# Self and cross attention: row maxima from 48-row stacks on the two halves of the array; split and division on GpSimd

### What does this kernel compute?

```
q, k, v = qkv split into heads
attn = softmax(einsum('bnhd,bmhd->bhnm', q, k) * SCALE)
sa = einsum('bhnm,bmhd->bnhd', attn, v)
x = x + gate_sa * (sa @ sa_proj_w + sa_proj_b)
...
attn_c = softmax(where(context_mask, -inf, einsum('bnhd,bshd->bhns', qc, kc) * SCALE))
ca = einsum('bhns,bshd->bnhd', attn_c, vc)
```

### Which lines change?

The six-row order of the parts in the stacks is permuted, so that rows 3 to 5 of each dimension are the products first x first, first x second and second x first. Stage a of the two attentions uses only these three: 48 rows plus the mask row. They lie in two new buffers, at partitions 0 and 64. The queries are there twice; of the keys, the first 1024 lie at partition 0 and the rest at partition 64. A pair of stage a matmuls then takes the lower and the upper half of the array (`tile_position`), one with keys of each half. Stage b still uses the full stack. The split of the negated maxima into two bf16 parts and the division by the sums of exponentials go from VectorE to GpSimd; o_sum and o_rec have two slots. The candidates of the top-16 stage share memory with the weights of cross attention, and semaphores are reused between stages.

```diff
-Q_ROWS = ((0, 3, 0), (3, 2, 1), (5, 1, 2))
-K_ROWS = ((0, 3, 0), (3, 2, 0), (5, 1, 0))
+Q_PARTS = (2, 1, 0, 0, 0, 1)
+K_PARTS = (0, 1, 2, 0, 1, 0)
+SHORT = 3 * D
+SHORT_ROWS = SHORT + 1
+TILE_ROWS = 64
+KEYS = TOK // 2
...
+        q_short = sb("q_short", [P, 2, TOK], BF16)
+        k_short = sb("k_short", [P, 2, KEYS], BF16)
...
-                        for at, times, part in Q_ROWS if dst is q_dram else K_ROWS:
-                            src = part_b[:, j % 2, part:part + (1 if dst is q_dram else times), 0:n]
-                            if dst is q_dram and times > 1:
-                                src = src.to_broadcast([P, times, n])
-                            sp.dma_start(rows[:, at:at + times, :], src).then_inc(put[j % 2], 16)
+                        part = part_b[:, j % 2, :, 0:n]
+                        if dst is q_dram:
+                            sp.dma_start(rows[:, 0:1, :], part[:, 2:3, :]).then_inc(put[j % 2], 16)
+                            sp.dma_start(rows[:, 1:6:4, :], part[:, 1:2, :].to_broadcast([P, 2, n])).then_inc(put[j % 2], 16)
+                            sp.dma_start(rows[:, 2:5, :], part[:, 0:1, :].to_broadcast([P, 3, n])).then_inc(put[j % 2], 16)
+                        else:
+                            sp.dma_start(rows[:, 0:3, :], part[:, 0:3, :]).then_inc(put[j % 2], 16)
+                            sp.dma_start(rows[:, 3:5, :], part[:, 0:2, :]).then_inc(put[j % 2], 16)
+                            sp.dma_start(rows[:, 5:6, :], part[:, 0:1, :]).then_inc(put[j % 2], 16)
...
+        def load_short(sp, h, slot, nk, loaded):
+
+            rows = bass.ds(h * D, D)
+            for half in range(2):
+                at = half * TILE_ROWS
+                keys = slice(half * KEYS, min(nk, (half + 1) * KEYS))
+                sp.dma_start(q_short[at:at + SHORT, slot, :], q_dram[rows, 3:6, :]
+                             ).then_inc(loaded[slot], 16)
+                sp.dma_start(k_short[at:at + SHORT, slot, 0:keys.stop - keys.start],
+                             k_dram[rows, 3:6, keys]).then_inc(loaded[slot], 16)
...
+                    load_short(sp, 0, 0, nk, loaded)
                     load_stack(sp, 0, 0, nk, loaded)
...
+                            load_short(sp, h + 1, 1 - e, nk, loaded)
                             load_stack(sp, h + 1, 1 - e, nk, loaded)
...
+                    def split_maxima(h, e, c):
+                        g = NQC * h + c
+                        pool.wait_ge(neg_ok, g + 1)
+                        wait(pool, mT_ok, g)
+                        pool.sem_inc(passed, 1)
+                        nc.gpsimd.tensor_copy(max_parts[:, 0:QT], neg_max[:, 0:QT]).then_inc(part_ok, 1)
+                        pool.wait_ge(part_ok, g + 1)
+                        nc.gpsimd.tensor_tensor(max_parts[:, QT:2 * QT], neg_max[:, 0:QT], max_parts[:, 0:QT], ALU.subtract
+                                                ).then_inc(parts_ok, 1)
+
+                    def divide(h, e, c):
+                        here = slice((c % 2) * QT, (c % 2 + 1) * QT)
+                        pool.wait_ge(inverse, NQC * h + c + 1)
+                        nc.gpsimd.tensor_tensor(tok[:, c * QT:(c + 1) * QT, bass.ds(h * D, D)], o_sum[:, here, 0:D],
+                                                o_rec[:, here, :].to_broadcast([P, QT, D]), ALU.mult).then_inc(o_step, 1)
...
-                            pe.wait_ge(loaded[e], 16 * (h - e) + 32)
+                            pe.wait_ge(loaded[e], 48 * (h - e) + 96)
                             if mask and isinstance(h, int) and h == 0:
-                                pe.wait_ge(mask_in, 32)
+                                pe.wait_ge(mask_in, 96)
 
                         wait(pe, a_read, n - 1)
                         i = a // 2
                         lo, hi = halves[a % 2]
                         bank = 2 * (a % 2)
                         q = c * QC + i * P
-                        for k0 in range(lo, hi, 512):
-                            w = min(512, hi - k0)
-                            last = nc.tensor.matmul(ps[:, bank + (k0 - lo) // 512, 0:w], q_stack[0:A_ROWS, e, q:q + P],
-                                                    k_stack[0:A_ROWS, e, k0:k0 + w], start=True, stop=True)
+                        k0 = 512 * (a % 2)
+                        for half in (1, 0):
+                            w = min(512, nk - half * KEYS - k0)
+                            at = half * TILE_ROWS
+                            last = nc.tensor.matmul(ps[:, bank + half, 0:w], q_short[at:at + SHORT_ROWS, e, q:q + P],
+                                                    k_short[at:at + SHORT_ROWS, e, k0:k0 + w], start=True, stop=True,
+                                                    tile_position=(at, 0))
                         last.then_inc(a_ready, 1)
...
                     def max_split(h, e, c):
                         g = NQC * h + c
-                        wait(dve, mT_ok, g)
+                        wait(dve, parts_ok, g)
                         dve.wait_ge(a_read, NA * (g + 1))
                         nc.vector.tensor_reduce(
                             neg_max[:, 0:QT], part_max[:, c % 2, 0:NA].rearrange("p (i s) -> p i s", s=2),
-                            axis=AX.X, op=ALU.max, negate=True).then_inc(m_step, 1)
-                        split_max(dve, QT, m_step, 2 * g, parts_ok)
+                            axis=AX.X, op=ALU.max, negate=True).then_inc(neg_ok, 1)
 
                     def add_groups(h, e, c):
 
                         g = NQC * h + c
                         dve.wait_ge(o_ps, g + 1)
-                        wait(dve, o_step, 2 * g)
+                        wait(dve, o_step, g - 1)
                         nc.vector.tensor_reduce(
-                            o_sum[:, 0:QT, :], ps[:, 7, :].rearrange("p (i j n) -> p i n j", i=QT, j=4)[:, :, 0:D + 1, :],
+                            o_sum[:, (c % 2) * QT:(c % 2 + 1) * QT, :],
+                            ps[:, 7, :].rearrange("p (i j n) -> p i n j", i=QT, j=4)[:, :, 0:D + 1, :],
                             axis=AX.X, op=ALU.add).then_inc(o_read, 1)
 
                     def invert(h, e, c):
 
-                        g = NQC * h + c
-                        dve.wait_ge(o_read, g + 1)
-                        nc.vector.reciprocal(o_rec[:, 0:QT, :], o_sum[:, 0:QT, D:D + 1]).then_inc(o_step, 1)
-
-                    def divide(h, e, c):
-                        g = NQC * h + c
-                        dve.wait_ge(o_step, 2 * g + 1)
-                        nc.vector.tensor_tensor(tok[:, c * QT:(c + 1) * QT, bass.ds(h * D, D)], o_sum[:, 0:QT, 0:D],
-                                                o_rec[:, 0:QT, :].to_broadcast([P, QT, D]), ALU.mult).then_inc(o_step, 1)
+                        here = slice((c % 2) * QT, (c % 2 + 1) * QT)
+                        dve.wait_ge(o_read, NQC * h + c + 1)
+                        nc.vector.reciprocal(o_rec[:, here, :], o_sum[:, here, D:D + 1]).then_inc(inverse, 1)
 
                     def finish(h, e, c):
                         add_groups(h, e, c)
                         invert(h, e, c)
-                        divide(h, e, c)
```

More of the change, by code:

```diff
@@ L103, in sem, with stage_sem @@
             return ctx.enter_context(nc.semaphore(name))
+        stage = ExitStack()
+        used = []
+        def stage_sem(name):
+            used.append(stage.enter_context(nc.semaphore(name)))
+            return used[-1]
         x_res = sb("x_res", [P, NT, C])
@@ L118, in build @@
         w_o = sb("w_o", [P, CB, C])
-        w_q = sb("w_q", [P, CB, C])
-        w_kv = sb("w_kv", [P, CB, 2 * C])
+        w_cross = sb("w_cross", [P, CB * 3 * C])
+        w_q = w_cross[:, 0:CB * C].rearrange("p (k n) -> p k n", k=CB)
+        w_kv = w_cross[:, CB * C:CB * 3 * C].rearrange("p (k n) -> p k n", k=CB)
+        cand = w_cross[:, 0:2 * QT * CANDS].rearrange("p (s i n) -> p s i n", s=2, i=QT)
         w_co = sb("w_co", [P, CB, C])
@@ L141, in build @@
         neg_max = sb("neg_max", [P, NT])
-        cand = sb("cand", [P, 2, QT, CANDS])
         max_parts = sb("max_parts", [P, P], BF16)
@@ L266, in _ @@
                     nc.gpsimd.memset(v_head[:, :, :, :], 0.0)
+                    nc.gpsimd.memset(q_short[:, :, :], 1.0)
+                    nc.gpsimd.memset(k_short[:, :, :], 0.0)
                     nc.gpsimd.memset(max_parts[:, :], 0.0)
@@ L521, in window_attention @@
             (loaded0, loaded1, v_ready, a_ready, step, parts_ok, mT_ok, mT_out, mrow_in, st_ok, p_ok, pv_ok, acc_out,
-             o_ps, o_read, o_step) = (sem(f"{pfx}_{n}") for n in (
+             o_ps, o_read, o_step) = (stage_sem(f"{pfx}_{n}") for n in (
                  "loaded0", "loaded1", "v_ready", "a_ready", "step", "parts", "mT", "mT_out", "mrow_in", "st", "p", "pv", "acc_out",
@@ L696, in attention @@
             MC = 2 * QT
[L697 to L700, removed]
```

(27 more changed lines are left out.)

### What does the profiler show before the change?

How to read it: one execution, slowest core, us unless ns; L and a number is a source line. 1 busy time by engine, 2 the same in 40 slices (tenths; PEclk the granted TensorE clock), 3 DMA queues, 4 the chain that set the end, 5 groups by cost and what they waited for, 6 DMA issues and landing times. The chain is left out here.

```text
span 3891.2 us, 68356 instructions
## 1 busy us (share of the span) xinstructions
PE 3272.1 (84%) x18661; PEld 1421.2 (37%) x18662; DVE 2802.1 (72%) x9321; ACT 2370.3 (61%) x3825; POOL 209.2 (5%) x691
## 2 busy tenths in 40 slices
PE   6667588887787788849779999999976999999979
PEld 5455233333333333335432322222233333333346
DVE  3435799899999899942268888888865777777731
ACT  1322588788888788821127777777753666666631
POOL 0001000000000000010000000000010000000011
PEclk8657799899999889979979999999987999999989
DMA  4522200000000000000140000000004000000000
GB/s 136 164 74 66 74 9 16 9 9 9 17 9 9 9 9 16 2 33 0 44 138 17 17 17 17 17 17 9 17 1 130 16 16 15 15 15 15 15 1 22
DMA packets 85065, 120.38 MB, mean 31 GB/s; under 512 B 13072, under 2 KB 70426, under 8 KB 84253
## 3 DMA queue, kind: packets, MB, share of 16 engines
q1 hardware_dynamic: 79613, 111.25, 9.4%
q10 hardware_dynamic: 5152, 5.71, 0.5%
HBM read 66.70 MB, written 49.69 MB: 30 GB/s over the span
## 5 line engine op out<-in xcount | busy, mean ns | idle before, releaser
L919 DVE TENSOR_REDUCE part_max<-ps 128x1 f32<-128x1024 f32 (+1 forms) x1024 | 1085.8, 1101 | 217.5 <-PE ps L788 208.6
L887 ACT ACTIVATE work<-ps 128x512 f32<-128x512 f32 (+1 forms) x1856 | 1046.8, 595 | 314.9 <-PE ps L804 268.5
L804 PE MATMUL ps<-q_stack,k_stack 99*128 99x512 bf16 (+1 forms) x1856 | 662.1, 388 | 45.6 <-ACT work L887 30.6
L788 PE MATMUL ps<-k_stack,q_stack 97*128 97x512 bf16 (+1 forms) x2048 | 559.6, 366 | 51.5 <-DMA k_stack<-k_rows 44.2
L1244 ACT ACTIVATE work<-ps 128x512 f32<-128x512 f32 (+1 forms) x832 | 465.5, 601 | 185.7 <-PE ps L1142 184.9
L817 PE MATMUL ps<-work,v_head 128*32 128x512 f32 (+1 forms) x3712 | 536.3, 608 | 0.0
L1139 PE MATMUL ps<-q_stack,k_stack 99*128 99x512 bf16 (+1 forms) x832 | 341.9, 411 | 136.9 <-ACT work L1244 120.1
L1304 DVE MAX8 cand<-hT 128x8 f32<-128x80 f32 (+1 forms) x2560 | 419.7, 227 | 33.8 <-ACT hT L1228 33.0
L1304 DVE MAX8 cand<-scratch 128x8 f32<-128x80 f32 (+1 forms) x2560 | 410.6, 227 | 43.6 <-ACT scratch L1228 34.9
L804 PEld LDWEIGHTS ps<-q_stack,k_stack 99*128 99x128 bf16 (+1 forms) x1856 | 154.7, 97 | 696.8 <-ACT work L887 602.1
L1118 PE MATMUL ps<-k_stack,q_stack 97*128 97x512 bf16 (+1 forms) x1024 | 240.7, 362 | 132.9 <-ACT scratch L1228 55.9
(11 more groups left out here) (181 smaller groups left out, 3234.7 us busy)
## 6 DMA issues: line engine op xcount, KB each, us to landing
q_stack<-q_rows SPq DMA_DIRECT2D x64, 384.0 KB, 3.7
q_rows<-work SPq DMA_DIRECT2D x32, 384.0 KB, 2.5
k_stack<-k_rows SPq DMA_DIRECT2D x32, 384.0 KB, 4.4
k_rows<-work SPq DMA_DIRECT2D x28, 384.0 KB, 2.5
k_stack<-k_rows SPq DMA_DIRECT2D x32, 300.2 KB, 4.1
q_rows<-work SPq DMA_DIRECT2D x32, 256.0 KB, 2.9
k_rows<-work SPq DMA_DIRECT2D x28, 256.0 KB, 2.9
q_stack<-max_T SPq DMA_DIRECT2D x384, 1.0 KB
```

The costliest lines, as they stand in the source:

```text
L788: last = nc.tensor.matmul(ps[:, bank + (k0 - lo) // 512, 0:w], q_stack[0:A_ROWS, e, q:q + P], k_stack[0:A_ROWS, e, k0:k0 + w], start=True, ...
L804: nc.tensor.matmul(out, k_stack[0:B_ROWS, e, u * P:u * P + w], q_stack[0:B_ROWS, e, c * QC:(c + 1) * QC], start=True, stop=True).then_inc( ...
L887: act.activation(probs[0:w, slot_of(e, c, u), :], ps[0:w, bank_of(e, c, u), :], ACT.Exp).then_inc(p_ok, 1)
L919: nc.vector.reduce_max(part_max[:, c % 2, a:a + 1], s, axis=AX.X).then_inc(a_read, 1)
```

### What were the times without the change?

| | before |
|---|---|
| median of 3 runs | 3899.22 us (3893.92 to 3902.1) |
| the profiled execution | 3892.69 us, span 3891.2 us |
| TensorE matmul busy | 3272.1 us (84%) |
| VectorE busy | 2802.1 us (72%) |
| ScalarE busy | 2370.3 us (61%) |
| GpSimd busy | 209.2 us (5%) |
| DMA | 120.38 MB, mean 31 GB/s |
| mean granted TensorE clock | 0.906 |

### What was predicted before the run?

TensorE, 97% busy in both attentions, was taken as the limit, with self attention's next score block mostly waiting for an exponential. 3899 - 76 + 8 = 3831 us; 3833 was stated, range 3770 to 3895.

### Faster or slower?

The kernel now needs 1.8% more time.

The changed kernel took 3969.63 us (median of 4, 3962.1 to 3973.66) against 3896.57 us for the kernel before: 1.0185 times as long, 95% interval 1.0162 to 1.0208. The profiled execution took 3973.66 us, span 3972.0 us, against 3892.69 us.

A forecast was written before the change was run, and what follows sets the result against it.

The forecast's parts named there:

- the halves' gain: Self and cross attention: row-maxima pairs on two array halves take about 0.22 us instead of 0.43, saving 38 us in each.
- the strongest way to slower: Both attentions: switches between full array and halves drain TensorE 0.15 us or more, 32 a unit; about 3925 us; slower 0.12.
- the likeliest case: Whole kernel: 76 us saved in the attentions, 8 us lost to loads; predicted 3833 us, faster 0.80.
- the forecast's parts: Self attention, per unit: four groups of about 0.1 us plus 0.2 in the two groups with transposes, giving 0.6 us.
- The loads: Start of each attention stage: six pieces instead of two before the first matmul, about 4 us a stage, 8 in all.
- GpSimd and VectorE: Attentions: VectorE loses three operations of about 0.2 us, only loosening 19% idle; GpSimd 1% busy, maxima have over 2 us slack.

### Why was the prediction wrong?

The kernel was forecast to become faster, 3833 us with a range of 3770 to 3895, and took 3969.6 us against 3896.6, 1.85% more. The forecast had two terms, 76 us saved by running pairs of matmuls on the two halves of the array (38 in each attention stage) and 8 us lost to more loads at the start of the stages, and none for the branch on data that made the measured difference. (The two terms give 3831 us; 3833 was stated.)

**Of the measured 73 us, 65 are one redone unit, and not the edit's work.** In the changed kernel one unit of the first block's top-16 attention failed the selection check and was computed again. From the check's last step to the output projection 88.9 us went by, 23.8 us in the kernel before. With the check's flags forced to zero the changed kernel took 3909.1 us instead of 3969.6, and the kernel before with flags forced to zero took 3897.3, as much as it had taken with them. But a copy of the kernel before, not changed at all, took 3965.7 us and redid one unit too, which began 14.4 us behind the check's last step as in the changed kernel. So did every other kernel that was run with working flags and the full check: the one with the new row order alone, the one with the candidates' new place alone, the changed one with the old row order, that one with its pairs on the full array, and the one with one matmul of each pair left out. The count condition of the check most likely raises the flag: with it left out, the kernel before took 3893.1 us, in a single execution. A count that depends on whether two scores are equal at the sixteenth place fits this, but no run looked at the scores. Why the kernel before was never flagged in the executions that it was compared by, 19 of them in the last series alone, while its unchanged copy had a median 1.8% higher, stays open. It is not the chip: the series ran on three of them, and on each the kernel before kept to 3886 to 3912 us. The profile does not show the values that the two worked on, and neither their inputs nor their memory was compared. What can be said is that no part of the edit is needed for the redo. The prediction could not have found it in the diff, and it gave no thought to the branch: it treated the time as fixed by the program alone.

**The step of the forecast that failed is the halves' gain, 76 us, which measured as about nothing.** A pair was to occupy TensorE 0.22 us instead of 0.43, eight times a unit. The two matmuls do run together, in 0.39 us where they had spanned 0.60. But a pair lies alone between two score blocks on the full array, and each change between full array and halves costs about 0.1 us: score block to pair 0.32 us and pair to score block 0.32, where the kernel before has 0.22 for both when nothing waits. These are no single rows: between 2150 and 2850 us, 421 of 429 steps from a score block to a pair took 0.31 to 0.32 us in the changed kernel, and 423 of 429 took 0.21 to 0.23 in the kernel before; none of the 430 steps from a pair to a score block took under 0.31, where 266 of 430 took 0.21 to 0.22 before. With the full array for the same pairs, and all else of the edit in place (but the old row order), self attention took 852.2 us against 852.3 on the halves and cross attention 744.5 against 742.1. Two changes a pair take what the overlap gives; the score blocks stay 0.64 us apart, close to the 0.66 that one full pair and one block of 512 columns took before:

```profile
2601.71 0.39 PE L804 MATMUL ps<-q_stack,k_stack 99*128 99x512 bf16 x1
2601.79 0.25 PEld L788 LDWEIGHTS ps<-k_stack,q_stack 97*128 97x128 bf16 x2
2601.94 0.60 PE L788 MATMUL ps<-k_stack,q_stack 97*128 97x512 bf16 x2
...
2602.37 0.38 PE L804 MATMUL ps<-q_stack,k_stack 99*128 99x512 bf16 x1
```

A second thing changed with it. Before, the weights of a stage a matmul were loaded while the matmul ahead ran, 0.15 us or more before its own start (2601.79 and 2601.94 above). On the halves every load in self attention starts within 0.01 us of its matmul, and one load takes 0.09 us. So the 0.1 us may be that load, which no longer runs ahead; the runs do not separate it from the change itself. With one of the two matmuls left out on the full array, a score block whose load came as late still followed after 0.26 us, 0.04 more than with an early one, so a late load by itself seems to explain less than half. The Trainium skill, TensorEngine Tiling (Array Packing), section Key Properties, states that changing the tiling mode, and not just the tile, drains TensorE; this trace agrees, with 0.1 us at each of the two changes. The prediction named this as the strongest way to slower, at 0.15 us or more a switch and 3925 us, and then did not charge any of it in the likeliest case. It also counted 32 switches a unit; eight pairs make 16, which at 0.1 us are 1.6 us against the 1.7 us that it let the overlap give. The value matmuls on column groups had hinted at the price of a change already: in the kernel before, the first of them starts 0.31 us after the score block ahead of it, where a block is 0.22 to 0.23 apart from the next.

**What those 0.2 us a pair would have been worth was sized right in self attention and at twice its size in cross.** Of 0.21 us a pair the prediction let 0.6 of 1.7 us a unit through to the end in self attention, 38 us, and 38 in cross. With one of the two matmuls left out on the full array the two stages became 38.3 and 19.3 us shorter (self 854.2 to 815.9, cross 745.1 to 725.8), and the kernel 61.8 us (3965.7 to 3903.9). So self attention came out as forecast, and cross attention, taken at the same 0.6 us a unit without a count of its own, at half. That the first agrees to the microsecond is luck: kernels that leave self attention alone differed by 5 us there (853.4 to 858.5), and the forecast's parts (0.1 us in each of four groups, 0.2 in two) were not measured one by one.

**The loads: right in kind and size.** Six pieces instead of two ahead of the first matmul lengthened TensorE's wait from 21.7 to 24.2 us at self attention and from 22.5 to 26.7 us at cross attention, 6.7 us in all against the forecast 8. From self to cross attention 112.2 us went by, against 106.5 before.

**GpSimd and VectorE: right that it changes nothing, for the reason given.** The split takes GpSimd 0.19 and 0.20 us and the division 0.29. TensorE never waited for the split maxima between 2150 and 2850 us. Between 2150 and 2850 us VectorE sat idle 113 us ahead of its row maxima instead of 81, so the work taken from it became idle time. The kernel with all of the edit but the halves and the row order shows the same: 852.2 us of self attention and 744.5 of cross, against 854.2 and 745.1 in the unchanged copy.

The edit's own worth is therefore the stages' sum: -3.5 us in cross attention, where some pairs stand two in a row and share the changes, nothing clear in self (+0.5, within the 5 us of the kernels that leave it alone), and about 6 us for loads. In time, with the redo on both sides, 3969.6 against 3965.7 us; with it on neither, 3909.1 against 3897.3. The stages explain about 3 us of the latter 11.8; the rest was not found, and the profiled executions of these two (3905.1 and 3906.2 us) do not have it. The edit is between no change and 0.3% slower. The range 3770 to 3895 does not hold even the 3909.1.

A last 13 us of the difference between the two profiles lies ahead of the redo, in the top-16 stage, with the same instructions but a lower granted TensorE clock (us, busy us and instructions of PE, PEld, DVE, ACT and POOL, clock, DMA share, GB/s; before, then after):

```profile
425.00:1655.00 1230.00, 986.98 (x7015) 444.66 (x7014) 1143.69 (x6581) 1007.16 (x1321) 109.93 (x519) 0.91 0.04 10
...
425.00:1668.00 1243.00, 1004.47 (x7016) 451.32 (x7014) 1145.41 (x6581) 1008.59 (x1321) 109.94 (x519) 0.90 0.04 10
```

It is not the edit's either. In the eleven traces this stage takes from 1225 us at a mean granted clock of 0.916 to 1243 us at 0.898, and kernels that do not have the edit lie at both ends: 1230 us at 0.912 in the kernel before, 1238 at 0.901 in its unchanged copy, 1241 at 0.901 in the same kernel with flags forced to zero.

### What carries over to other kernels?

Before a difference between two kernels is explained, run the kernel before once more, unchanged, in the place of the changed one: here it was 1.8% away from itself. Where a program has branches on data, look in both traces for a stretch that only one of them has, ahead of any theory on the lines that were edited. When matmuls on parts of the array are mixed with matmuls on the whole of it, charge every change between the two (0.1 us here) and look for an order that puts the small ones side by side; a lone pair pays twice and wins once. Such an order was not run here. What speaks for it is cross attention, where some pairs stand two in a row and the stage became 2.5 to 3.5 us shorter.

### What did the runs show of the hardware?

Two 49-row matmuls at rows 0 and 64 of the array ran at the same time: 0.39 us for both, the time of one. The change from the full array to the halves and back cost 0.1 us each way: 0.31 to 0.32 us from a 512-column matmul to the next where it is 0.21 to 0.23 without the change. In self attention the weight loads for the halves no longer started ahead, under the matmul before. The cost of the change shows also where pairs follow one another: in cross attention two pairs in a row start 0.54 us after two score blocks, and the next score blocks start 0.54 us after those pairs, that is two matmul times of 0.21 and once 0.1. Timeline of after in cross attention:

```profile
3409.95 0.60 PE L866 MATMUL ps<-q_stack,k_stack 99*128 99x512 bf16 x2
...
3410.49 0.61 PE L849 MATMUL ps<-k_short,q_short 49*128 49x512 bf16 x4
...
3411.03 0.88 PE L866 MATMUL ps<-q_stack,k_stack 99*65 99x512 bf16 x2
```

Four matmuls (x4) span 0.61 us there; before, four on the full array spanned 0.84 to 0.85.
